# Cross attention: queries and keys from split operands, all masks tiled, and an edge bias as one bf16 product

**Profile.** The page is one execution under the profiler, slowest core; times in us unless marked ns, Lnnn a source line. Parts: engine busy times, 40 slices in busy tenths (PEclk is TensorE's granted clock), DMA queues, the critical chain, the costliest instruction groups (busy, mean ns, idle before and its releaser), DMA issues. The chain is left out here.

```text
span 821.4 us, 30456 instructions
## 1 busy us (share of the span) xinstructions
PE 772.1 (94%) x12874; PEld 649.5 (79%) x12874; DVE 511.3 (62%) x1088; ACT 435.4 (53%) x905; POOL 317.7 (39%) x393
## 2 busy tenths in 40 slices
PE   5899999999999888999999999986999999999996
PEld 5788888888888666777777777754898898898894
DVE  5768877788876965776776776623554354355342
ACT  5645455554554466898888888853432332332330
POOL 3423334433433542262242242214562462462462
PEclk9999999999999998999999999997999999999999
DMA  7111102023101021342422323204120120120110
GB/s 274 61 38 43 54 26 79 3 78 117 53 28 41 27 81 40 132 162 77 115 64 77 115 64 132 88 28 161 58 78 27 51 77 26 51 77 0 51 52 26
DMA packets 31454, 58.07 MB, mean 71 GB/s; under 512 B 3872, under 2 KB 4128, under 8 KB 31392
## 3 DMA queue, kind: packets, MB, share of 16 engines
q1 hardware_dynamic: 31392, 57.18, 21.4%
HBM read 44.59 MB, written 12.58 MB: 70 GB/s over the span
## 5 line engine op out<-in xcount | busy, mean ns | idle before, releaser
L287 POOL TENSOR_TENSOR a_stage<-a_stage,a_rs 128x512 f32<-128x512 f32 x64 | 65.7, 1045 | 106.4 <-DVE a_rs L468 106.2
L1020 DVE TENSOR_REDUCE b_mx<-bank 128x8 f32<-128x384 f32 x128 | 67.8, 550 | 24.2 <-PE bank L1150 24.2
L1492 ACT ACTIVATE c_relu<-bank 128x256 f32<-128x256 f32 x64 | 24.3, 380 | 100.6 <-PE bank L119 100.6
L954 ACT ACTIVATE b_probT<-bank 128x512 f32<-128x512 f32 x128 | 66.4, 605 | 20.4 <-PE bank L1163 20.2
L119 PE MATMUL bank<-c_xT_hi,e_up_hi 128*128 128x256 f32 x256 | 72.3, 283 | 1.5 <-DVE c_xT_lo L1547 1.5
L119 PE MATMUL bank<-c_xT_lo,e_up_hi 128*128 128x256 f32 x256 | 72.1, 282 | 0.0
L119 PE MATMUL bank<-c_xT_hi,e_up_lo 128*128 128x256 f32 x256 | 72.1, 282 | 0.0
L892 POOL TENSOR_TENSOR b_kmask<-b_k_flat,b_place_of 128x1024 f32<-128x1024 f32 x32 | 60.0, 1895 | 31.0 <-PE bank L1150 31.0
L1024 DVE TENSOR_TENSOR b_prob<-bank,b_mx 128x384 f32<-128x384 f32 x128 | 67.4, 548 | 0.0
L341 ACT ACTIVATE a_stage<-a_stage 128x512 f32<-128x512 f32 x64 | 40.3, 630 | 49.3 <-DVE a_stage L460 48.9
L1163 PE MATMUL bank<-ident,b_prob 128*128 128x128 f32 x512 | 63.7, 278 | 0.1
(11 more groups left out here) (201 smaller groups left out, 2159.8 us busy)
## 6 DMA issues: line engine op xcount, KB each, us to landing
a_xin<-in_x SPq DMA_DIRECT2D x8, 512.0 KB, 4.0
a_xres<-in_x SPq DMA_DIRECT2D x16, 256.0 KB, 3.4
after_attention<-a_yo SPq DMA_DIRECT2D x16, 256.0 KB, 2.0
b_xin<-after_attention SPq DMA_DIRECT2D x16, 256.0 KB, 2.7
b_xres<-after_attention SPq DMA_DIRECT2D x16, 256.0 KB, 3.3
b_cin<-in_ctx SPq DMA_DIRECT2D x16, 256.0 KB, 2.9
b_cin_v<-in_ctx SPq DMA_DIRECT2D x16, 256.0 KB, 2.7
after_window<-b_yo SPq DMA_DIRECT2D x16, 256.0 KB, 2.7
```

The costliest lines, as they stand in the source:

```text
L287: pool.tensor_tensor(prob[:, r], prob[:, r], rs[:, r].unsqueeze(2).to_broadcast([P, GH, SEQ]), ALU.mult).then_inc(prob_ready, 1)
L954: act.activation(probT[:, r], work.tile(u)[:].rearrange("p (g t) -> p g t", t=P), ACT.Copy)\
L1020: dve.tensor_reduce(mx[:, r, :], scores_of(r), AX_X, ALU.max).then_inc(mx_ready, 1)
```

**Starting point.**

| what | value |
|---|---|
| median of 3 runs | 824.08 us (822.41 to 825.96) |
| the profiled execution | 823.08 us, its span 821.4 us |
| granted TensorE clock | 0.985 on the mean, 1.00 from 340 to 540 us |
| busy, whole span | PE 772.1 us (94%), DVE 511.3 (62%), ACT 435.4 (53%), POOL 317.7 (39%) |
| busy from 340 to 540 us (of 200 us) | PE 192.80, DVE 137.47, ACT 168.83, POOL 66.79 us |
| one slot, from the first mask product of its second half to that of the next slot's (456.27 to 471.48 us) | 15.21 us |
| ScalarE, copy of 128x512 float32 out of PSUM (`b_oT`), mean | 599 ns |

**Reference program.**

```python
x = x + _L0_xattn_ref(_layernorm(x), ctx_4096, ...)     # x and ctx: 32 x 64 x 512

q = Wq @ x + bq;  k = Wk @ cond + bk;  v = Wv @ cond + bv    # 64 x 64 on channels
k, v = pad(k, 8 left, 7 right), pad(v, ...)             # zeros, so no bias in the pads
dots[t, w] = q[:, t] . k[:, t + w] * 8 ** -0.5          # 8 heads, a window of 16 keys
out = Wo @ (softmax(dots) applied to v's window) + bo
```

**Patch.**

- Queries and keys (from the second query and the third key on) are made by three products of rounded high parts and remainders (`split3`) instead of one float32 product. ScalarE makes the high parts, GpSimd the remainders; the weights are split once.
- The normalisation of the rows moves from ScalarE to VectorE.
- The mask of the first bank is written by four 32x32 products, as that of the other three banks was.
- The padded keys' bias is held as three bf16 rows of a 128x128 tile, and one bf16 product per edge adds it.
- The waits ahead of a score group are placed before the last product of the attention group that precedes it.

```diff
         def query(m):
-            wait(pe, xln_ready, m + 1)
             work.wait_free(pe, "Q", m)
-            pe.matmul(work.tile("Q")[:], w_two["q"], xln[:], start=True, stop=True).then_inc(work.full_sem("Q"), 1)
+            if isinstance(m, int) and m == 0:
+                pe.wait_ge(xln_ready, 1)
+                ins = pe.matmul(work.tile("Q")[:], w_two["q"], xln[:], start=True, stop=True)
+            else:
+                if isinstance(m, int):
+                    pe.wait_ge(w_lo, 1)
+                wait(pe, xlo_ready, m)
+                ins = split3(pe, work.tile("Q")[:], split_weights(0), lambda b, k: x_hl[b][:], 1)
+            ins.then_inc(work.full_sem("Q"), 1)
...
+            if isinstance(m, int) and m < 2:
+                pe.wait_ge(c_loaded, 16 * m + 16)
+                ins = pe.matmul(work.tile("K")[:], w_two["k"], cin[:], start=True, stop=True)
+            else:
+                wait(pe, clo_ready, m - 1)
+                ins = split3(pe, work.tile("K")[:], split_weights(1), lambda b, k: c_hl[b][:], 1)
+            ins.then_inc(work.full_sem("K"), 1)
...
-                    ins = pe.matmul(work.tile(u)[:, n * P:(n + 1) * P], outside[:, edge, :], bv_diag[:],
+                    ins = pe.matmul(work.tile(u)[:, n * P:(n + 1) * P], outside[:, edge, :], bv_three[:],
                                     start=False, stop=True)
...
-            pe.matmul(score[0][:, 0:2 * HQ * KEYS], ident_b[:],
-                      band[:].unsqueeze(1).to_broadcast([P, 2 * HQ, KEYS]), start=True, stop=False)
-            for r in range(1, 4):
+            for r in range(4):
                 rows = slice(r * QB, (r + 1) * QB)
                 for j in range(4):
                     pe.matmul(score[r][j * QB:(j + 1) * QB, 0:2 * HQ * KEYS], ident_b[rows, rows],
...
+                        if (s, g, j) == (1, HPR - 1, 3) and real(m + 1):
+                            before_scores(m + 1, p)
                         ins = pe.matmul(work.tile(u)[j * QB:(j + 1) * QB, at:at + VC],
                                         probT[:, r, 2 * s + pair, j * QB:(j + 1) * QB],
...
+        def rows_high(m):
+            wait(act, xln_ready, m + 1)
+            work.wait_full(act, "Q", m - 1)
+            act.activation(x_hl[0][:], xln[:], ACT.Copy).then_inc(xhi_ready, 1)
+
+        def cond_high(m):
+            wait(act, c_loaded, 16 * m + 16)
+            work.wait_full(act, "K", m - 1)
+            act.activation(c_hl[0][:], cin[:], ACT.Copy).then_inc(chi_ready, 1)
...
+        def cond_low(m):
+            wait(pool, chi_ready, m - 1)
+            pool.tensor_tensor(c_hl[1][:], cin[:], c_hl[0][:].bitcast(F32), ALU.subtract).then_inc(clo_ready, 1)
+
+        def rows_low(m):
+            wait(pool, xhi_ready, m)
+            pool.tensor_tensor(x_hl[1][:], xln[:], x_hl[0][:].bitcast(F32), ALU.subtract).then_inc(xlo_ready, 1)
...
             v_out(i, 1)
             if real(i + 2):
-                apply_norm(i + 2)
+                cond_high(i + 2)
+                rows_high(i + 2)
...
             softmax_of(i, 1)
+            if real(i + 2):
+                apply_norm(i + 2)
             if real(i - 1):
                 y_out(i - 1)
```

More of the change, by code:

```diff
@@ L127 @@
 WindowPool = namedtuple("WindowPool", "constants add_norm spread_keys rest")
-WindowAct = namedtuple("WindowAct", "scale_biases apply_norm k_out q_out rest")
-WindowVector = namedtuple("WindowVector", "groups layernorm clear_pads softmax_of rest")
+WindowAct = namedtuple("WindowAct", "scale_biases weights_high rows_high k_out q_out rest")
+WindowVector = namedtuple("WindowVector", "groups layernorm apply_norm clear_pads softmax_of rest")
 WindowTensor = namedtuple("WindowTensor", "key query query_read scores values rest")
@@ L312, in gpsimd @@
                 normalise(d, 1, r)
-            if d in (1, 2, 3):
-                window.constants(d - 1)
+            if d in (1, 2, 3, 5):
+                window.constants({1: 0, 2: 1, 3: 2, 5: 3}[d])
     def scalar(act, window):
@@ L398, in scalar @@
                 q_out(d + 1, 0)
-            else:
-                window.apply_norm(1)
             for r in range(4):
@@ L414, in scalar @@
             if d == DUOS - 2:
-                window.apply_norm(0)
                 window.scale_biases()
+        window.weights_high()
+        window.rows_high(1)
     def vector(dve, window):
@@ L545, in vector @@
             values_out(d, 1)
+            if d == DUOS - 2:
+                window.apply_norm(0)
             if not more:
@@ L555, in vector @@
                     x_lo(d + 2, p)
+        window.apply_norm(1)
         y_out(DUOS - 1, 1)
@@ L698, in attention_phase, with window_phase @@
     return Attention(sync, gpsimd, scalar, vector, tensor, work, score_freed)
-def window_phase(nc, ctx, psum, consts, x, cond, w_four, b_four, w_spare, attention, x_stored, y, out, early):
+def window_phase(nc, ctx, psum, consts, x, cond, w_four, b_four, bv, w_spare, attention, x_stored, y, out, early):
     x_t, c_t, y_t = (a.rearrange("(n t) f -> n t f", t=P) for a in (x, cond, y))
@@ L728, in window_phase @@
     head_of, place_of = sb("head_of", [P, 2 * XH]), sb("place_of", [P, HQ])
-    outside = sb("outside", [P, 2, P])
-    bv_diag, bq_scaled, bo_all = sb("bv_diag", [P, P]), sb("bq_scaled", [P, 1]), sb("bo_all", [P, 1])
-    pow_half, eps, minus = (sb(n, [P, 1]) for n in ("pow_half", "eps", "minus"))
+    outside = sb("outside", [P, 2, P], BF16)
+    bv_rows, bv_parts, bv_three = sb("bv_rows", [P, P]), sb("bv_parts", [P, 3, P], BF16), sb("bv_three", [P, P], BF16)
+    bq_scaled, bo_all = sb("bq_scaled", [P, 1]), sb("bo_all", [P, 1])
+    pow_half, eps = sb("pow_half", [P, 1]), sb("eps", [P, 1])
     carrier = sb("carrier", [P, 1])
@@ L736, in window_phase @@
     stats, mv = sb("stats", [P, 6]), sb("mv", [P, 2])
-    veps, rstd, shift = (sb(n, [P, 1]) for n in ("veps", "rstd", "shift"))
+    veps, rstd = sb("veps", [P, 1]), sb("rstd", [P, 1])
     xln, k_flat = sb("xln", [P, DIM]), sb("k_flat", [P, DIM])
@@ L742, in window_phase @@
     prob = [ctx.enter_context(nc.sbuf_tensor(f"b_prob{i}", [P, 4, 2 * HQ, KROWS], F32, side="right")) for i in range(2)]
+    w_hl = [ctx.enter_context(nc.sbuf_tensor(f"b_w_{part}", [P, 4, P], F32R, side="right")) for part in ("hi", "lo")]
+    c_hl, x_hl = ([ctx.enter_context(nc.sbuf_tensor(f"b_{n}_{part}", [P, DIM], F32R, side="right")) for part in ("hi", "lo")]
+                  for n in ("cin", "xln"))
     mx = sb("mx", [P, 4, 2 * HQ])
@@ L763, in window_phase @@
         sem(n) for n in ("x_loaded", "w_loaded", "bias_loaded", "c_loaded", "cv_loaded"))
-    const_step, band_ready, place_ready, pow_ready = (
-        sem(n) for n in ("const_step", "band_ready", "place_ready", "pow_ready"))
-    pads_zeroed, ones_ready, outside_ready = sem("pads_zeroed"), sem("ones_ready"), sem("outside_ready")
+    const_step, place_ready, pads_zeroed = sem("const_step"), sem("place_ready"), sem("pads_zeroed")
     biases_ready, bo_ready = sem("biases_ready"), sem("bo_ready")
@@ L770, in window_phase @@
     xln_ready = sem("xln_ready")
+    w_lo, chi_ready, clo_ready = sem("w_lo"), sem("chi_ready"), sem("clo_ready")
+    xhi_ready, xlo_ready = sem("xhi_ready"), sem("xlo_ready")
     kmask_ready = sem("kmask_ready")
@@ L787, in load_first @@
             sp.dma_start(b_sb[:], b_four).then_inc(bias_loaded, 16)
+            sp.dma_start(bv_rows[:], bv.partition_broadcast(P)).then_inc(bias_loaded, 16)
         def load_x(m):
@@ L795, in load_key @@
         def load_key(m):
-            work.wait_full(sp, "K", m - 1)
+            if isinstance(m, int) and m <= 2:
+                work.wait_full(sp, "K", m - 1)
+            else:
+                wait(sp, clo_ready, m - 2)
             sp.dma_start(cin[:], c_t[m]).then_inc(c_loaded, 16)
@@ L836, in constants @@
             if part == 0:
-                pool.memset(pow_half[:], -0.5).then_inc(pow_ready, 1)
-                pool.memset(eps[:], LN_EPS).then_inc(pow_ready, 1)
-                pool.memset(minus[:], -1.0).then_inc(pow_ready, 1)
+                pool.memset(pow_half[:], -0.5).then_inc(const_step, 1)
+                pool.memset(eps[:], LN_EPS).then_inc(const_step, 1)
                 pool.memset(head_of[:], 1.0).then_inc(const_step, 1)
@@ L845, in constants @@
                     pool.memset(kmask[:, :, c], 0.0).then_inc(pads_zeroed, 1)
-                pool.wait_ge(const_step, 3)
+                pool.wait_ge(const_step, 5)
                 pool.affine_select(out=head_of[:], in_=head_of[:], compare_op=ALU.is_ge, fill=0.0, base=0,
                                    pattern=[[-XHD, 2 * XH]], channel_multiplier=1).then_inc(const_step, 1)
-                pool.memset(outside[:, 0, 0:PADL], -1.0).then_inc(outside_ready, 1)
-                pool.memset(outside[:, 1, P - QB + PADL:P], -1.0).then_inc(outside_ready, 1)
-                pool.wait_ge(const_step, 4)
+                pool.memset(outside[:, 0, 0:PADL], -1.0).then_inc(const_step, 1)
```

(134 more changed lines are left out.)

**After the run.** The edit saved 1.4% of the run time.

The changed kernel takes 811.41 us (median of 6 runs, 809.71 to 816.02), against 824.10 us before in the same comparison (6 runs): the ratio is 0.9855, 95% interval 0.982 to 0.989, so it is faster by 12.7 us, or by about 9 to 15. The profiled execution took 815.7 us with a span of 814.0.

What follows compares the result with a forecast made beforehand. TensorE's sequence was taken to bound cross attention until ScalarE binds; savings of 0.9 to 1.3 us a slot, taken as about 0.9 over 16 slots, gave 14.5 us, less perhaps 1 us at the start: 810 us, range 801 to 819.

Steps and rivals of the forecast that it cites:

- That TensorE sets the slot, and ScalarE still fits: Cross attention: TensorE, busy 192.80 of 200 us, paces a slot of about 15.2 us; ScalarE, with 0.4 us more, fits at over 90%.
- The mask, 0.4 us a slot: Cross attention scores: replacing the 0.25 us full-array mask product by four tiled ones saves 0.2 us, twice a slot.
- Query and key, 0.3 us: Cross attention: three split products at 0.70 us replace a float32 product of 0.86, saving 0.16 each, 0.3 us a slot.
- The edges of the values, 0.2 us: Value products: an edge's bias goes from 0.22 us in float32 to about 0.1 in bf16, 0.2 us for both edges.
- The waits drawn ahead of attend's last product: Cross attention, before each of the two score groups: the earlier waits may hide 0 to 0.2 us more at each.
- the 0.9 that was taken as likely: Cross attention: total saving per slot of about 0.9 us, from a span of 0.9 to 1.3 of 15.2 us.
- About 1 us for splitting the bias and the weights: Start of the kernel: splitting the weights and the bias was said to cost perhaps 1 us.
- The slower way, the key's operands coming late: Key product: late ScalarE copy and GpSimd subtraction stall TensorE over 1.5 us a slot, near 834 us; chance of slower 0.05.

**Why the prediction was right, and which step missed.**

The measured outcome, 824.10 to 811.41 us, has one main cause: TensorE's own sequence sets the length of a slot of cross attention, and the change made that sequence 0.74 us shorter (15.25 to 14.50 us a slot), which over some 15.5 slots is 11.5 of the 12.7 us.

- **That TensorE sets the slot, and ScalarE still fits:** right. With query and key put back to float32 products, ScalarE's busy time over 120 us fell from 107.61 to 97.25 us, and the slot grew from 14.50 to 14.85 us and the kernel to 816.61 us. Had ScalarE been the limit, it would have got shorter.
- **The mask, 0.4 us a slot:** right in size. In the trace masks and scores went from 1.65 to 1.44 us, twice a slot. The four new tiled products were not as cheap as the twelve, whose 0.04 us had been taken for all (0.17 us to the first score with sixteen), but the scores behind them took 0.09 us less, which was not forecast. With the full-array mask put back the slot took 14.96 us, 0.46 more, and the kernel 819.93 us.
- **Query and key, 0.3 us:** right in size, at 0.16 us each, but only half of it in the way that was forecast. Three products were counted at 0.23 us each, 0.70 in all; they take 0.79, since the first keeps TensorE 0.32 us, so the products themselves save 0.07 us. The other 0.09 us came from a gain that was not forecast: the first product starts that much sooner behind the transposes than the float32 one did (1.66 us after they begin instead of 1.75). With float32 query and key put back, both pieces returned. That the two add up to 0.16 is luck. The page "FP8 and Floating Point Precision" of the Trainium skill, section "TensorE Precision Notes", counts 4 passes for a true float32 product; the trace comes near that, with 0.86 us for the float32 product against 0.23 us from one product of split operands to the next, 3.7 times as much.
- **The edges of the values, 0.2 us:** right. They lost 0.24 us a slot in the trace, and with float32 edges put back the slot took 14.76 us, 0.26 more, and the kernel 816.25 us.
- **The waits drawn ahead of attend's last product, "0 to 0.2 us more at each of the two score groups":** wrong in sign. Attend, the products of the probabilities with the values, grew from 1.53 and 1.34 us, from its start to the mask, to 1.68 and 1.46. Of two kernels with the full-array mask, the one with the waits behind attend had a slot of 14.69 us and 1.53 and 1.33 us for attend, the other 14.96. So this part costs 0.27 us a slot, and it is why the slot gained 0.74 us and not the 0.9 that was taken as likely (or 1.3 at the most). Why waiting there costs more is open: TensorE idles 0.26 us in either place, and the last product then comes on top. It also leaves little of the mask's gain: mask and waits both undone cost only 0.19 us a slot (14.69 against 14.50).
- **About 1 us for splitting the bias and the weights:** not settled. The two half slots of self attention behind the splitting of the bias took 16.36 and 16.99 us in two profiled executions without it and in two with it (within 0.01 us), and 1.2 and 1.5 us more together in two others with it. The weights' part was not measured apart.
- **The slower way, the key's operands coming late:** did not come about. GpSimd's remainder was ready 0.8 us before the key product began.

The sum came out near, forecast 14.5 us less at 0.9 a slot, measured 12.7 at 0.74, because three of its terms had the right size, two of them by gains and losses that were not forecast, and because the waits, which stood in it at nothing, cost a third of what the other three gained and no more.

**What to carry to other kernels.**

Where one engine runs without a gap, price a change by the starts of its instructions and not by their durations, and take each piece together with the one ahead of it: an operand of another type can start earlier and hide its gain in the neighbour. A wait is not made free by drawing it ahead of an instruction on the same engine: here that cost 0.27 us a slot, perhaps because what had been running out during the wait then came behind it. An engine at 90%, as ScalarE here, need not be the limit, and the test is to take work off it and see whether anything gets shorter.

**What the runs showed of the hardware.**

- A product in another tile shape does not follow at the pace of its predecessors: attend's records, two to a product, begin every 0.01 us (126 in 1.26 us), but from the start of its last two to the mask there are 0.14 us, with a full-array mask (0.15) as with a tiled one. The page "TensorEngine Tiling (Array Packing)" of the Trainium skill, section "Key Properties", says "Mode switching requires drain"; the gap agrees with that, though no run here separates the drain from the weight loads of that product and of the mask.
- Sixteen tiled mask products of 32x384 delayed the first score by 0.17 us, twelve by 0.04, so the four new ones were not quite free; the scores behind them took 1.27 us instead of 1.36, which gave most of that back.
- The granted clock fell at different places in the profiled executions before and after: 0.86 from 40 to 50 us and 0.79 from 310 to 320 in the one, 0.83 from 90 to 100 and from 130 to 140 and 0.50 from 282 to 286 in the other. Two spans are then no measure of a difference of 1%, while the slots of cross attention at clock 1.00 repeat: nine of the changed kernel took 14.50 us each, those before 15.21 to 15.28.
